# A graph layer's first sums taken into the stage that builds its count strips, each in one run of TensorE

## The chip, the cores and the metric

The kernel runs on one core of one Trainium2 chip. The metric is the device time of one execution in microseconds (us), the median of three runs. Five engines work beside each other and meet at semaphores: TensorE (PE; its weight loads are shown as PEld), VectorE (DVE), ScalarE (ACT), GpSimd (POOL) and SyncE (SP), which here only issues transfers.

## What is computed

`x` has 6250 nodes of 256 features, `src` and `dst` hold 200000 edges, sorted by `dst`. Three graph layers follow one another, then a loop of 30 steps, each with a residual sum (both parts are cut to their core here):

```python
def gnn(x, W, b, gamma, beta, src, dst):        # on the row-normalised x
    # self loops added; norm = deg^-1/2 of both ends
    for i in range(3):
        h = x @ W[i]
        h = segment_sum(h[row] * norm[:, None], col, num_segments=n) + b[i]
        x = relu(layernorm(h) * gamma[i] + beta[i])
    return x
x = x + gnn(layernorm(x), ...)
x = x + ffn(layernorm(x), ...)                  # 30 steps: tanh, silu, layernorm, matmul with W
```

## The kernel before, in words

The nodes make T = 49 tiles of 128. The sum over edges becomes matrix products: for each tile of destination nodes a *strip* of 128 x 49 x 128 counts (edges from each source to each destination) is built, and the layer's sum of a tile is 49 products of strip and `h`, accumulated in one PSUM bank. `h` is scaled by deg^-1/2 and kept as two half-precision parts, hi and lo, side by side, so that one product has 512 columns.

**The head** (L157 to L429) loads the edges and `x`, casts and stores the tables that later stages gather from, and finds where each of the 22 windows of a tile begins among the sorted edges (11 counts over a row of 1664 chunk ends at L338, a gather of 11 x 98 rows on GpSimd at L301, 11 counts of 128 at L396). It has three blocks with a barrier after each. SP issues the stores and the load of `x` in the first; row statistics (L392) and their inverse roots (L429) stand at the end.

**The strip stage** (L475 to L654) goes over the tiles with five engines in a pipeline (`pipeline`, L33: each engine runs its own copy of `stage(k, u)`, in order). For tile k, SP and GpSimd load 22 windows of 256 edges (L490); VectorE makes 0/1 tables from them, `hot_src` (L553) and six pieces of `hot_key` (L559); TensorE makes the counts in 11 groups of two windows, four products of 294 columns each (L588), into two PSUM buffers of two banks that alternate; ScalarE copies each group out into the strip (L637, L641), and TensorE may fill a buffer again once that copy is done (`win_out`). ScalarE then issues the strip's store to the table `count_tab` (L653). Beside this, TensorE counts the degrees (49 products with one column, L573), GpSimd turns them into scales (L513 to L517), and the first layer's `h` of one tile is made per step: VectorE normalises (L539), TensorE turns and multiplies (L598, L609), ScalarE and VectorE write hi and lo (L625, L533). A small block after it adds up all degrees and sets a flag (L664 to L678) that says if every edge was counted; if not, `uncounted_layers` does the layers in another way. With these inputs it is `counted_layers` (L1111) that does the work.

**The layers**, `counted_layers`, go three times over the 49 tiles. SP loads strips into four slots (L1153); TensorE does the 49 products of a tile (`sum_up`, L1168), then the turn of the tile before (L1189) and the next layer's product of the one before that (L1197). ScalarE copies the lo half out (L1230), GpSimd adds the node's own row (the self loop, L1348 and L1352), VectorE adds the hi half, scales, adds the bias and takes statistics (L1299 to L1265), GpSimd makes the root (L1354), VectorE normalises (L1310); ScalarE scales, shifts and clips (L1238) and writes the next hi (L1245), VectorE the next lo (L1330). At the end of a layer TensorE starts the next one's first tile ahead, on 46 of its 49 products. The loop of 30 steps (from L1415) follows.

Of the kernel before, what the change touches and what calls it, by code (L numbers as in the profile page):

```python
# [46 lines left out]
def build_gnn_ffn(nc, x, src, dst, gnn_w, gnn_b, gnn_gamma, gnn_beta, ffn_ln_w, ffn_ln_b, ffn_w, ffn_b, out):  # L47
# [23 lines left out]
    with root:  # L71
# [12 lines left out]
        def row(buf, t):  # L84
# [14 lines left out]
        dst_tab = dram("dst_tab", [CH, P], F32)  # L99
# [20 lines left out]
        iota_part = sb(gnn, "iota_part", [P, 1])  # L120
        ones_h = sb(gnn, "ones_h", [P, 1], F16)
# [8 lines left out]
        x_loaded, edges_loaded, params_loaded = sem("x_loaded"), sem("edges_loaded"), sem("params_loaded")  # L130
# [5 lines left out]
        thr_loaded, find, idx_made, rows_got, start_stored, start_loaded = (  # L136
            sem(s) for s in ("thr_loaded", "find", "idx_made", "rows_got", "start_stored", "start_loaded"))
        bound, bound_pe, bound_pool = sem("bound"), sem("bound_pe"), sem("bound_pool")
        fw_loaded, fw_turned, fw_dve, fw_sum = (sem(s) for s in ("fw_loaded", "fw_turned", "fw_dve", "fw_sum"))
        starts = sb(gnn, "starts", [1, W_ALL], I32)  # L140

        early = gnn.enter_context(ExitStack())
        with nullcontext(early) as ph:
# [15 lines left out]
            with nc.Block() as block:  # L159
                @block.sync  # L160
                def _(sp):
                    n_full = FULL_CB * P * P
                    n_rows = n_full + FULL_ROWS * P
                    for i, (nat, e) in enumerate(((dst_nat, dst), (src_nat, src))):
                        sp.dma_start(nat[:, 0:FULL_CB, :],
                                     e[0:n_full].rearrange("(b p e) -> p b e", p=P, e=P)).then_inc(edges_loaded, 16)
                        sp.wait_ge(pad_set, i + 1)
                        sp.dma_start(nat[0:FULL_ROWS, FULL_CB, :],
                                     e[n_full:n_rows].rearrange("(p e) -> p e", e=P)).then_inc(edges_loaded, 16)
                        sp.dma_start(nat[FULL_ROWS:FULL_ROWS + 1, FULL_CB, 0:REST],  # L170
                                     e[n_rows:E].rearrange("(p e) -> p e", p=1)).then_inc(edges_loaded, 16)

                    sp.wait_ge(part_done, 1)
                    sp.dma_start(dst_tab.rearrange("(b p) e -> p b e", p=P), dst_f[:, :, :]).then_inc(dst_stored, 16)
                    with nc.allow_non_contiguous_dma(reason="two small tables"):
                        sp.wait_ge(minmax_done, 1)
                        sp.dma_start(most_tab.rearrange("b p -> p b"), tmax[:, :]).then_inc(tabs_stored, 16)
                        sp.wait_ge(minmax_done, 2)
                        sp.dma_start(least_tab.rearrange("b p -> p b"), tmin[:, :]).then_inc(tabs_stored, 16)
                    sp.wait_ge(part_done, 2)  # L180
                    sp.dma_start(src_tab.rearrange("(b p) e -> p b e", p=P), src_f[:, :, :]).then_inc(keys_stored, 16)
# [3 lines left out]
                    sp.dma_start(state[:, 0:T - 1, :],  # L185
                                 x[0:(T - 1) * P, :].rearrange("(t p) d -> p t d", p=P)).then_inc(x_loaded, 16)
                    sp.wait_ge(pad_set, 3)
                    sp.dma_start(state[0:LAST, T - 1, :], x[(T - 1) * P:N, :]).then_inc(x_loaded, 16)

                @block.scalar  # L190
                def _(act):
                    act.wait_ge(base_made, 1)
                    act.dma_start(base_tab.rearrange("(t j) -> t j", t=T), w_base[:, :]).then_inc(base_stored, 16)
                    act.wait_ge(base_stored, 16)
                    act.dma_start(thr[:, :], base_tab.rearrange("(p g) -> p g", g=WG)).then_inc(thr_loaded, 16)
                    for i in range(L):
                        act.dma_start(w_gnn[:, i, :, :],
                                      gnn_w[i, :, :].rearrange("(k p) d -> p k d", p=P)).then_inc(params_loaded, 16)
# [3 lines left out]
                        with nc.allow_non_contiguous_dma(reason="two vectors onto partitions"):  # L202
                            for j, v in enumerate((gnn_gamma, gnn_beta)):
                                act.dma_start(cols2[:, i, j, :],
                                              v[i, :].rearrange("(k p) -> p k", p=P)).then_inc(params_loaded, 16)
                    act.dma_start(w_nat[:, :, :], ffn_w.rearrange("(k p) c -> p k c", p=P)).then_inc(fw_loaded, 16)
                    act.dma_start(fb[:, :], ffn_b.partition_broadcast(P)).then_inc(fw_loaded, 16)
                    with nc.allow_non_contiguous_dma(reason="two vectors onto partitions"):
                        act.dma_start(lnw[:, :], ffn_ln_w.rearrange("(k p) -> p k", p=P)).then_inc(fw_loaded, 16)
                        act.dma_start(lnb[:, :], ffn_ln_b.rearrange("(k p) -> p k", p=P)).then_inc(fw_loaded, 16)  # L210
                    act.wait_ge(params_loaded, 16 * 6 * L)

                @block.gpsimd
                def _(pool):
                    g = nc.gpsimd
                    g.iota(w_base[:, :], [[WIN, WPT]], base=0, channel_multiplier=P,
                           allow_small_or_imprecise_dtypes=True).then_inc(base_made, 1)
                    g.iota(iota_row[:, :], [[1, P]], base=0, channel_multiplier=0, allow_small_or_imprecise_dtypes=True)
# [15 lines left out]
                def _(dve):  # L234
# [19 lines left out]
                                           ALU.mult, ALU.add).then_inc(key_done, 1)  # L254

        with ExitStack() as ph:
            wide = sb(ph, "wide", [P, CB, WP])  # L260
# [1327 lines left out]
```

## Time and profile before

| what | us |
|---|---|
| median of three runs (4079.04 to 4081.77) | 4080.22 |
| the profiled execution | 4084.16 |
| its span, first to last instruction | 4082.3 |
| head, up to the strip stage | 0 to 146.5 |
| strip stage and flag | 146.5 to 766.7 |
| three layers | 779.5 to 2469.8 |
| loop of 30 steps | 2469.8 to 4082.3 |

The stretches are read off the timeline: the strip stage begins with the barrier after L429, the first layer with the first product at L1168. The mean granted clock of TensorE is 0.971 of full speed (2.4 GHz). Over the span TensorE is busy for 3757.9 us, VectorE 2399.4, GpSimd 1959.7, ScalarE 1635.4.

### The profile page before, as it was taken

What the parts mean: (1) busy time and instruction counts of PE and PEld (TensorE: products, weight loads), DVE (VectorE), ACT (ScalarE), POOL (GpSimd) and SP (SyncE); (2) the same over time, 40 slices, a digit from 0 to 9 for tenths busy, and PEclk for the clock granted to TensorE, in tenths of its full rate; (3) what the DMA queues carried; (4) which work ended last, traced back from release to release, by engine and by line L of the source; (5) the groups of instructions that cost most, each with busy time, mean ns of one, the idle gap of its engine ahead of it and who ended that gap; (6) DMA issues with size and microseconds to landing.
All of it is one profiled execution on the core that took longest, in us unless ns stands there. A gap on an engine that the chain in (4) does not pass through costs nothing. (4 is left out here: it accounts for less than half of the span.)

```text
span 4082.3 us, 74221 instructions
## 1 busy us (share of the span) xinstructions
PE 3757.9 (92%) x21504; PEld 2515.2 (62%) x21505; DVE 2399.4 (59%) x7167; ACT 1635.4 (40%) x2438; POOL 1959.7 (48%) x1738
## 2 busy tenths in 40 slices
PE   0378877799999999999999998999999999999999
PEld 0245545444444444444444446888888888888888
DVE  3699999422222222222455556777777777777776
ACT  0266666311111111111000005666666666666665
POOL 1466676211111111111232336777777777777776
PEclk8699999899999999999999998999999999999999
DMA  6144444433333333332545442000000000000001
GB/s 140 51 130 136 139 130 145 164 137 142 142 131 121 142 142 141 130 138 107 188 176 183 169 147 69 0 0 0 0 0 0 0 0 0 0 0 0 0 0 63
DMA packets 189523, 357.62 MB, mean 88 GB/s; under 512 B 122515, under 2 KB 164229, under 8 KB 164384
## 3 DMA queue, kind: packets, MB, share of 16 engines
q1 hardware_dynamic: 150458, 261.73, 19.4%
q10 hardware_dynamic: 26118, 93.89, 5.9%
q0 software_dynamic: 12896, 1.38, 0.7%
q8 instruction: 24, 0.39, 0.0%
q14 instruction: 27, 0.22, 0.0%
HBM read 261.99 MB, written 94.93 MB: 87 GB/s over the span
## 5 line engine op out<-in xcount | busy, mean ns | idle before, releaser
L1538 PE MATMUL h_ps<-w_scan,zt 128*128 128x256 f32 x5880 | 1409.8, 380 | 0.0
L1538 PEld LDWEIGHTS h_ps<-w_scan,zt 128*128 128x128 f32 x5880 | 1055.8, 191 | 106.8
L1168 PE MATMUL acc<-h_split,strips 128*128 128x512 f16 x4802 | 1048.3, 380 | 20.3 <-DMA strips<-count_tab 19.1
L1469 DVE SCALAR_TENSOR_TENSOR state<-h_ps,zrs,b_up 128x256 f32 (+1 forms) x1421 | 620.6, 472 | 392.8 <-PE h_ps L1538 392.7
L1504 POOL TENSOR_TENSOR h<-h,state 128x1792 f32<-128x1792 f32 x210 | 837.7, 3989 | 2.5 <-ACT h L1435 2.5
L1168 PEld LDWEIGHTS acc<-h_split,strips 128*128 128x128 f16 x4802 | 470.1, 98 | 585.7 <-DMA strips<-count_tab 13.6
L1230 ACT ACTIVATE low<-acc 128x256 f32<-128x256 f32 x147 | 56.3, 383 | 1482.6 <-PE acc L1168 1482.6
L588 PE MATMUL win_ps<-hot_key,hot_src 128*128 128x294 f16 x2156 | 383.9, 313 | 167.8 <-DVE hot_key L559 135.2
L1168 PE MATMUL acc<-state,strips 128*128 128x512 f16 x2401 | 528.0, 380 | 6.9 <-DMA strips<-count_tab 5.7
L1448 ACT ACTIVATE z<-h 128x1792 f32<-128x1792 f32 x210 | 356.7, 1698 | 413.8 <-POOL h L1504 413.8
L1299 DVE TENSOR_TENSOR total<-acc,low 128x256 f32<-128x256 f32 x147 | 62.4, 424 | 771.2 <-POOL low L1352 771.2
L1484 DVE BATCH_NORM_STATS2 zst<-z 128x6 f32<-128x256 f32 x1470 | 498.5, 409 | 7.8 <-ACT z L1448 7.8
L1528 PE MATMUL zt_ps<-ident,z 128*128 128x128 f32 x2940 | 460.4, 274 | 17.4 <-ACT z L1448 17.4
L1427 ACT ACTIVATE zt<-zt_ps 128x512 f32<-128x512 f32 x840 | 429.9, 537 | 106.6 <-PE zt_ps L1528 106.6
L1352 POOL TENSOR_TENSOR low<-low,own 128x256 f32<-128x256 f32 x147 | 106.6, 725 | 708.9 <-ACT low L1230 708.9
L1528 PEld LDWEIGHTS zt_ps<-ident,z 128*128 128x128 f32 x2940 | 376.5, 142 | 101.8 <-ACT z L1448 18.3
L1168 PEld LDWEIGHTS acc<-state,strips 128*128 128x128 f16 x2401 | 235.0, 98 | 287.5 <-issue 8.5
L637 ACT ACTIVATE strip<-win_ps 128x588 f16<-128x588 f32 (+1 forms) x539 | 334.3, 637 | 185.4 <-PE win_ps L588 173.7
L588 PEld LDWEIGHTS win_ps<-hot_key,hot_src 128*128 128x128 f16 x2156 | 191.0, 103 | 334.1 <-issue 155.5
L1435 ACT ACTIVATE h<-state 128x1792 f32 (+1 forms) x210 | 356.6, 1699 | 8.5 <-PEq L1145 8.5
L559 DVE TENSOR_TENSOR hot_key<-iota_g,key_rel 128x2352 f16<-128x2352 f16 (+1 forms) x294 | 354.2, 1272 | 0.0
L1517 POOL TENSOR_TENSOR zrs<-zve,neg_half 128x7 f32<-128x7 f32 x210 | 312.7, 1489 | 17.5
(147 smaller groups left out, 2400.8 us busy)
## 6 DMA issues: line engine op xcount, KB each, us to landing
strips<-count_tab SPq DMA_DIRECT2D x147, 1568.0 KB, 6.5
count_tab<-strip ACTq DMA_DIRECT2D x49, 1568.0 KB, 5.4
ev<-key_tab SPq DMA_DIRECT2D x686, 2.0 KB, 1.7
ev<-key_tab POOLq DMA_DIRECT2D x392, 2.0 KB, 1.9
resid_tab<-yb ACTq DMA_DIRECT2D x49, 128.0 KB, 6.6
resid<-resid_tab SPq DMA_DIRECT2D x1, 6272.0 KB, 22.4
state<-in_x_dram SPq DMA_DIRECT2D x1, 6144.0 KB
x_in<-in_x_dram ACTq DMA_DIRECT2D x48, 128.0 KB, 6.9
```

The costliest lines, as they stand in the source:

```text
L559: v.tensor_tensor(hot_key[:, g * GW:(g + n) * GW, :, :], iota_g[:, :, :, :].rearrange("p s d c -> p (s d) c").unsqueeze(1) .to_broadcast([ ...
L588: last = nc.tensor.matmul(win_ps[b][:, j, 0:KEYS], hot_src[:, u, g * GW + j, :, c], hot_key[:, g * GW + j, :, c], start=c == 0, stop=c == ...
L637: last = nc.scalar.activation(strip[:, u, :, first:first + full * WIN].rearrange("p s (j d) -> p s j d", d=WIN), win_ps[b][:, 0:full, 0:KE ...
L1168: last = nc.tensor.matmul(acc[r][:, :], strips[:, r, s * P:(s + 1) * P], h_ab[i % 2][:, s, :], start=s == 0, stop=s == T - 1)
L1427: nc.scalar.activation(zt[:, u, 4 * j:4 * j + 2 * tiles(j), :].rearrange("p a b -> p (a b)"), zt_ps[j][:, 0:n], ACT.Copy).then_inc(zt_copi ...
L1435: nc.scalar.activation(h2[:, u, :, :], scan_h[:, bass.ds(g * TS, TS), :], ACT.Tanh, scale=RES_SCALE).then_inc(tanh_done, 1)
L1448: nc.scalar.activation(z[:, w, :, :], h2[:, w, :, :], ACT.Silu, scale=RES_SCALE).then_inc(z_done, 1)
L1469: last = v.scalar_tensor_tensor(scan_h[:, bass.ds((sh % G) * TS + i, 1), :].rearrange("p a d -> p (a d)"), h_ps[j][:, a * D:(a + 1) * D], ...
L1484: last = v.bn_stats(zst[:, i, :], z[:, u, i, :])
L1504: nc.gpsimd.tensor_tensor(h2[:, u, :, :], h2[:, u, :, :], scan_h[:, bass.ds((k % G) * TS, TS), :], ALU.add).then_inc(h2_done, 1)
L1528: last = nc.tensor.transpose(zt_ps[j][:, (2 * a + c) * P:(2 * a + c + 1) * P], z[:, u, 2 * j + a, c * P:(c + 1) * P], ident[:, :])
L1538: last = nc.tensor.matmul(h_ps[j][:, a * D:(a + 1) * D], zt[:, u, 4 * j + 2 * a + c, :], w_scan[:, c, :], start=c == 0, stop=c == KC - 1)
```

## The change

The first layer's sums move from `counted_layers` (whose loops now run over layers 1 and 2 only) into the strip stage: tile t's sum is taken from the strip in SBUF, one step of TensorE after its counts. For that, `h` of all tiles must be there when the first sum begins, and with it the degrees. So the head now turns `x` tile by tile and multiplies it with a centred `w0` (TensorE and ScalarE, results in `state`), and gets the degrees from the sorted edges: for each of the 11 x 98 gathered pieces, now three chunk rows of 128 long, VectorE counts the edges of each of six nodes (11 x 6 counts of 384 elements). `dst_tab` is stored three times, shifted, for that gather. The three blocks of the head become one. The self loop is put into the strip by GpSimd (it adds the identity to the strip's own 128 columns), so that the layers lose the two additions of `own`; the counting of all edges is done by ScalarE's copies, which now give their sums out as well (`accum_out`), one more small result for each of the 12 copies. The degree products, the per-tile scales and the per-tile `h` leave the strip stage. `uncounted_layers` is fitted to the new tables.

The order on TensorE is the point named in the title: `shares` gives all 49 products of a sum to the last of the 11 groups, so that a step is 11 groups of counts (with one turn after the fifth and one product after the fourth group), then 49 products of the tile before.

The diff, cut to its core (indentation shortened):

In the head, SyncE, at its end:

```diff
+sp.wait_ge(near, WG * (WIN + 1))
+sp.dma_start(deg_tab.rearrange("t (h e) -> (t h) e", h=2),
+             degs_w[:, :, :].rearrange("p g d -> p (g d)")).then_inc(deg_stored, 16)
+sp.wait_ge(deg_stored, 16)
+sp.dma_start(degs_n[:, :], deg_tab[:, :]).then_inc(deg_loaded, 16)
+sp.dma_start(src_tab.rearrange("(b p) e -> p b e", p=P), src_f[:, :, :]).then_inc(tabs_stored, 16)
...
+    sp.dma_start(most_tab.rearrange("b p -> p b"), tmax[:, :]).then_inc(tabs_stored, 16)
+    sp.dma_start(least_tab.rearrange("b p -> p b"), tmin[:, :]).then_inc(tabs_stored, 16)
...
+sp.wait_ge(tabs_stored, 48)
```

In the head, ScalarE, behind the issues of all loads of `x` and the parameters (and between the steps the issues of eight small vectors), then TensorE's two steps of a tile:

```diff
+def raw_out(t):
+    act.wait_ge(prod, t + 1)
+    nc.scalar.activation(state[:, t, :], h_ps[:, 0:D], ACT.Copy).then_inc(raw_made, 1)
+for t in range(T):
+    act.wait_ge(x_turned, t + 1)
+    if t >= 2:
+        act.wait_ge(prod, t - 1)
+    nc.scalar.activation(xt[:, t % 2, :, :].rearrange("p c n -> p (c n)"), xt_ps[:, 0:D],
+                         ACT.Copy).then_inc(xt_copied, 1)
+    if t >= 1:
+        raw_out(t - 1)
```

```diff
+def turn(t):
+    if t % TS == 0:
+        c = t // TS
+        pe.wait_ge(x_loaded[c], 32 if c == XC - 1 else 16)
+    if t >= 1:
+        pe.wait_ge(xt_copied, t)
...
+        last = nc.tensor.transpose(xt_ps[:, c * P:(c + 1) * P], xs[:, t, c * P:(c + 1) * P], ident[:, :])
...
+def multiply(t):
+    if t == 0:
+        pe.wait_ge(w0_made, KC)
+    pe.wait_ge(xt_copied, t + 1)
+    if t >= 1:
+        pe.wait_ge(raw_made, t)
+    for c in range(KC):
+        last = nc.tensor.matmul(h_ps[:, 0:D], xt[:, t % 2, c, :], w0[:, c, :],
+                                start=c == 0, stop=c == KC - 1)
...
+for t in range(T):
+    turn(t)
+    if t >= 1:
+        multiply(t - 1)
```

In the head, VectorE, the degrees:

```diff
+v.tensor_scalar(rel[:, g % 2, :], got_row(g), thr[:, g:g + 1], 1000.0, ALU.subtract, ALU.min).then_inc(near, 1)
+dve.wait_ge(near, g * (WIN + 1) + 1)
+for d in range(WIN):
+    if d >= 1 or g >= 1:
+        dve.wait_ge(near, g * (WIN + 1) + 1 + d)
+    v.tensor_scalar(hit[:, :], rel[:, g % 2, :], float(d), None, ALU.is_equal, ALU.add,
+                    accum_out=degs_w[:, g, d:d + 1]).then_inc(near, 1)
```

In the strip stage, the shares of the 11 groups and GpSimd's steps:

```diff
+FIRST = NG - 1
...
+shares = [0] * FIRST + [T // (NG - FIRST) + (1 if j < T % (NG - FIRST) else 0) for j in range(NG - FIRST)]
...
+                    pool.wait_ge(win_out, (t + 1) * NG)
+                    own = strip[:, u, bass.ds(t, 1), :].rearrange("p a d -> p (a d)")
+                    g.tensor_tensor(own, own, ident_h[:, :], ALU.add).then_inc(loops_added, 1)
+                    if late(t, 1):
+                        pool.wait_ge(counts_kept, t + 1)
+                    g.tensor_tensor(counts_sum[:, :], counts_sum[:, :], counts[:, u, :], ALU.add).then_inc(counts_kept, 1)
...
+                    pool.wait_ge(degs_seen, 1)
+                    g.tensor_tensor(dinv[:, :], deg1[:, :], neg_half[:, :], ALU.pow).then_inc(dinv_ready, 1)
...
+                    pool.wait_ge(stat_ch, (t + 1) * 6)
+                    g.tensor_tensor(rstd[:, bass.ds(t, 1)], variance(t), neg_half[:, 0:1], ALU.pow).then_inc(tile_rstd, 1)
```

VectorE (`sum_out(t)`, with t = k - 3, is called behind the second pair of `hot_key` of tile k):

```diff
+def sum_out(t):
...
+    dve.wait_ge(low_out, t + 1)
+    if late(t, 1):
+        dve.wait_ge(xr_made, t)
+    v.tensor_tensor(total[:, :], acc_of(t)[:, 0:D], low[:, :], ALU.add).then_inc(both, 1)
+    dve.wait_ge(both, t + 1)
+    v.scalar_tensor_tensor(total[:, :], total[:, :], scale_down[:, 0, bass.ds(t, 1)],
+                           rows3[:, 0, 0, :], ALU.mult, ALU.add).then_inc(biased, 1)
...
+    v.bn_stats(row(stats6, t), total[:, :]).then_inc(stat_ch, 1)
+    statistics(dve, tiny, t * 6, t)
...
+    if isinstance(k, int) and k == 0:
+        dve.wait_ge(dinv_ready, 1)
...
+        for s in range(T):
+            dve.wait_ge(hi_made, s + 1)
+            v.scalar_tensor_tensor(h_split[:, s, D:2 * D], state[:, s, :], scale_x[:, s:s + 1],
+                                   h_split[:, s, 0:D], ALU.mult, ALU.subtract).then_inc(lo_made, 1)
```

TensorE, behind the counts of each group g:

```diff
+if is_tile(t) and late(k, 1) and shares[g]:
+    if done == 0:
+        pe.wait_ge(loops_added, t + 1)
+        if late(t, 2):
+            pe.wait_ge(both, t - 1)
+    for s in range(done, done + shares[g]):
...
+        last = nc.tensor.matmul(acc[1 - u][:, :], strip[:, 1 - u, s, :], h_split[:, s, :],
+                                start=s == 0, stop=s == T - 1)
+    done += shares[g]
+    if done == T:
+        last.then_inc(strip_done, 1)
+t = k - 4
+if g == 3 and is_tile(t):
+    pe.wait_ge(xt_copied, T + t + 1)
...
+        last = nc.tensor.matmul(h_ps[:, 0:D], xt[:, c, :], w_gnn[:, 1, c, :],
...
+t = k - 3
+if g == 4 and is_tile(t):
+    pe.wait_ge(xr_made, t + 1)
```

ScalarE, behind the copy of group g, and the copy itself:

```diff
+def store(t, u):
+    act.wait_ge(loops_added, t + 1)
...
+    t = k - 2
+    if g == 1 and is_tile(t):
+        act.wait_ge(strip_done, t + 1)
+        if late(t, 1):
+            act.wait_ge(both, t)
+        nc.scalar.activation(low[:, :], acc[u][:, D:2 * D], ACT.Copy).then_inc(low_out, 1)
+    if g == 3 and is_tile(k - 1) and late(k, 1):
+        store(k - 1, 1 - u)
+    t = k - 3
+    if g == 5 and is_tile(t):
...
+    t = k - 4
+    if g == 6 and is_tile(t):
+        act.wait_ge(prod, T + t + 1)
+        nc.scalar.activation(row(h_ab[1], t)[:, 0:D], h_ps[:, 0:D], ACT.Copy,
...
+                win_ps[b][:, 0:full, 0:KEYS].rearrange("p j (s d) -> p s j d", d=WIN), ACT.Copy,
+                accum_out=counts[:, u, g:g + 1])
```

In `counted_layers`, on every engine (GpSimd's as the example):

```diff
-    for i in range(L):
+    for i in range(1, L):
```

## Rows read from the trace of the kernel before

**Rows 1.** Windows: stretch, length, each engine's busy time, TensorE clock, DMA share, GB/s.

```profile
0.00:146.50 146.50, 10.24 (x40) 8.38 (x41) 65.18 (x150) 0.03 (x1) 28.04 (x30) 0.74 0.44 98
146.50:773.00 626.50, 483.27 (x4853) 304.61 (x4853) 565.68 (x647) 385.83 (x736) 399.23 (x540) 0.92 0.43 130
773.00:1356.70 583.70, 571.54 (x2685) 279.28 (x2685) 146.72 (x488) 74.56 (x192) 93.79 (x147) 0.99 0.38 139
```

**Rows 2.** Timeline of the head: start, length, engine, line, operation [idle before].

```profile
41.82 15.65 SPq L188 DMA_DIRECT2D state<-in_x_dram  x1
58.00 1.48 DVE L332 COPY wide<-tmax 128x1274 f32<-128x1274 f32 x1 [37.38 <-PEq L159]
...
111.59 16.10 DVE L392 BATCH_NORM_STATS2 stats<-state 128x6 f32<-128x256 f32 x49
...
137.96 8.18 POOL L429 TENSOR_TENSOR rstd<-mv,neg_half 128x49 f32<-128x49 f32 x1 [34.81 <-DVEq L435]
```

**Rows 3.** Lines L338 and L396, VectorE counting: times min/median/max, first and last start.

```profile
L338 DVE TENSOR_SCALAR_CACHE_REDUCE junk<-most_ps,thr x11: 1949/1951/1952, 64.5 to 84.4; 98x1664 f32<-98x1664 f32 x11
...
L396 DVE TENSOR_SCALAR_CACHE_REDUCE junk<-got,thr x11: 327/346/347, 127.6 to 132.4; 98x128 f32<-98x128 f32 x11
L396 DVE DVE_READ_ACCUMULATOR junk<-got,thr x11: 80/83/83, 127.9 to 132.6; 98x1 f32 x11
```

**Rows 4.** DMA in the first 60 us: rate in 1.5 us slices, one issue.

```profile
GB/s 0 107 302 283 311 303 170 259 235 326 364 161 40 80 29 52 14 12 133 107 49 48 57 85 116 144 219 363 351 363 387 384 354 349 347 346 348 348 349 349
...
chunk_least<-tmin SPq DMA_DIRECT2D x1, 6.5 KB, 26.9
```

**Rows 5.** Lines L553, L618 and L490 of the strip stage, as in Rows 3.

```profile
L553 DVE TENSOR_TENSOR hot_src<-iota_row_g,src_row x49: 3082/3084/3086, 157.4 to 743.1; 128x5632 f16<-128x5632 f16 x49
...
L618 ACT ACTIVATE degs<-deg_ps x49: 166/166/171, 179.8 to 759.0; 128x1 f32 x44, 128x1 f32<-128x1 f32 x5
...
L490 POOL DMA_DIRECT2D ev<-key_tab x392: 534/534/649, 149.2 to 732.7; - x196
```

**Rows 6.** Timeline of the strip stage: first tile, then one in the middle.

```profile
160.41 7.23 DVE L559 TENSOR_TENSOR hot_key<-iota_g,key_rel 128x2352 f16<-128x2352 f16 x6
...
503.22 0.47 ACT L625 ACTIVATE h_split<-c_h_ps,scale_up 128x256 f32 x1 [0.73 <-issue]
503.88 0.91 PEld L588 LDWEIGHTS win_ps<-hot_key,hot_src 128*128 128x128 f16 x8 [2.26 <-issue]
...
504.62 1.21 ACT L637 ACTIVATE strip<-win_ps 128x588 f16<-128x588 f32 x2 [0.93 <-PE win_ps L588]
...
506.08 0.66 ACT L637 ACTIVATE strip<-win_ps 128x588 f16<-128x588 f32 x1 [0.24 <-PE win_ps L588]
...
510.75 2.61 ACT L637 ACTIVATE strip<-win_ps 128x588 f16<-128x588 f32 x4
```

**Rows 7.** Timeline of one tile of the first layer's sums.

```profile
825.30 0.38 ACT L1230 ACTIVATE low<-acc 128x256 f32<-128x256 f32 x1 [10.10 <-PE acc L1168]
...
825.58 0.80 ACT L1238 ACTIVATE xt<-xt_ps,cols 128x128 f32<-128x128 f32 x2
...
825.97 10.46 PEld L1168 LDWEIGHTS acc<-h_split,strips 128*128 128x128 f16 x49
...
829.47 0.75 DVE L1310 TENSOR_SCALAR xr<-total,mv,rstd 128x256 f32<-128x256 f32 x1 [0.66 <-POOL rstd L1354]
...
836.54 0.36 PEld L1189 LDWEIGHTS xt_ps<-ident,xr 128*128 128x128 f32 x2
```

**Rows 8.** Timeline between the strip stage and the first sums.

```profile
779.50 23.30 PE L1168 MATMUL acc<-h_split,strips 128*128 128x512 f16 x98 [13.55 <-DMA strips<-count_tab]
```

**Rows 9.** Windows of 4 and 6 us in the strip stage.

```profile
514.00:518.00 4.00, 1.01 (x6) 0.66 (x7) 4.00 (x3) 0.78 (x3) 3.67 (x3) 0.91 0.89 350
518.00:524.00 6.00, 6.00 (x70) 3.98 (x69) 5.59 (x8) 3.25 (x5) 4.28 (x9) 0.50 0.27 41
```

**Rows 10.** Line L515 of GpSimd in the strip stage, as in Rows 3.

```profile
L515 POOL TENSOR_TENSOR dinv<-deg,neg_half x49: 538/1504/3417, 180.3 to 759.5; 128x1 f32 x44, 128x1 f32<-128x1 f32 x5
```

More of the change, by code:

```diff
@@ new lines, in _ @@
+                    for g in range(WG):
+                        if g >= 1:
+                            dve.wait_ge(find, WG + g)
+                        v.tensor_scalar(junk[0:WP, 0:P], got_row(g)[:, 0:P], thr[:, g:g + 1], None, ALU.is_lt, ALU.add,
+                                        accum_out=rest[:, g:g + 1]).then_inc(find, 1)
+                    dve.wait_ge(find, 2 * WG)
+                    v.scalar_tensor_tensor(start_f[:, :], whole[:, :], float(P), rest[:, :], ALU.mult, ALU.add).then_inc(rest_found, 1)
@@ L565, in _ @@
+                    v.tensor_scalar(flags[:, 1:2], total_ps[0:1, 1:2], float(E + T * P), None, ALU.is_equal).then_inc(flag_made, 1)
+                    dve.wait_ge(flag_made, 2)
+                    v.tensor_tensor(flag[:, :], flags[:, 0:1], flags[:, 1:2], ALU.mult).then_inc(flag_made, 1)
                 @block.tensor
                 def _(pe):
-                    def degrees(t, u):
-                        pe.wait_ge(win_out, (t + 1) * NG)
-                        if late(t, 2):
-                            pe.wait_ge(deg_out, t - 1)
-                        for s in range(T):
-                            last = nc.tensor.matmul(deg_ps[u][:, 0:1], strip[:, u, s, :], ones_h[:, :], start=s == 0, stop=s == T - 1)
-                        last.then_inc(deg_made, 1)
@@ L576, in stage @@
                     def stage(k, u):
-                        if is_tile(k):
-                            for g in range(NG):
+                        done = 0
+                        for g in range(NG):
+                            if is_tile(k):
                                 if g == 0:
@@ L681, in build_gnn_ffn @@
+                            other(k, u, g)
+                        if isinstance(k, int) and k == 0:
+                            act.wait_ge(scales_made, L + 1)
+                            for s in range(T):
+                                nc.scalar.activation(h_split[:, s, 0:D], state[:, s, :], ACT.Copy,
+                                                     scale=scale_x[:, s:s + 1]).then_inc(hi_made, 1)
+                    pipeline(act, T, 6, 2, stage)
         strips = sb(h_stack, "strips", [P, RING, T * P], F16)
@@ L1207, in _ @@
                         with act.If(counted(act) == 1):
-                            for i in range(L):
+                            for i in range(1, L):
                                 h_out = h_ab[(i + 1) % 2]
```

734 lines of the change are left out of this document (390 added, 344 removed).

## The prediction

> **What bounds the kernel now.** I read the windows by stage first. In the strip stage VectorE is busy for 565.7 of 626.5 us and TensorE for 483.3; in the first layer TensorE is busy for 571.5 of 583.7 us and VectorE for 146.7 [rows 1]. The two stages have different limits, so work of the one can lie beside work of the other. In the strip stage `hot_src` starts 49 times between 157.4 and 743.1, a tile every 12.20 us (585.7 / 48) [rows 5], and a tile takes VectorE 565.7 / 49 = 11.5 us. In the layer the 49 weight loads of a sum pace the products: from 825.97 to the turn at 836.54, 10.57 us a sum [rows 7]. With turn and product a tile there costs 583.7 / 49 = 11.9 us [rows 1]. Before and after the change the other two layers and the loop of 30 steps are the same; they end the span behind 1356.7, and I take them as unchanged (2 us less, since the first layer's last turns and products no longer stand between them).
>
> The profiled execution took 4084.2 us, 3.9 over the median of 4080.2. The sum is made against the former, and 3.9 is taken off at the end.
>
> **The period of the new stage.** The two things that were 12.2 and 11.9 us apart in time are now done by one TensorE in strict order: 11 groups of counts (the window run W), then 49 products (the sum run S). As all products stand behind the last group, ScalarE's copies have nothing to do while the sum runs (two PSUM buffers, both filled within W), and TensorE waits for copies while W runs. So the period is W + S; it would only be their maximum if the products were spread between the groups.
>
> S is 10.57 us [rows 7], at full clock.
>
> W goes by ScalarE. From the first group's weights (503.88) to the first copy (504.62) is 0.74 us; a copy takes 0.66; the copy that ended at 505.28 gave its buffer back, and the next copy from it began at 506.08, 0.80 later; and three copies and a short one take 2.61 us from 510.75, so some 0.73 between starts when nothing else holds them, which is (0.66 + 0.80) / 2, the loop of two buffers [rows 6]. In the new stage the eleventh group needs the buffer that the ninth copy frees, so W holds nine copies, and then 0.6 until the last group is through (0.22 of hand-off and half of the 0.91 for eight weight loads [rows 6]). Between the copies ScalarE now also does: the lo half 0.38, relu 0.80 (both [rows 7]), the next hi 0.47, and the issue of the store, which holds it for some 0.6 (0.73 of "issue" idle stands at 503.22 [rows 6]): 2.25 us. While it does these, TensorE refills both buffers, so they cost their own length. TensorE's turn (0.36 [rows 7]) and product stand in its own waits between groups, behind those same 2.25 us, and cost nothing; without that cover about 0.5.
>
> New on each copy is `accum_out`, and the trace shows no ScalarE instruction that gives out a sum. Bounds: nothing, if the sum is taken on the way; 0.25 us, if a further instruction as long as ScalarE's shortest (0.166 [rows 5]) follows with a hand-off. VectorE's like for it, the read of its accumulator, takes 0.083 [rows 3]. I take 0.125, the mean of 0.083 and 0.166. At 0.125 a copy (0.785) is about as long as the buffer loop allows ((0.785 + 0.80) / 2 = 0.79), so 0.1 more is left for waits. W = 0.74 + 9 x 0.785 + 2.25 + 0.6 + 0.1 = 10.75, and the period 21.32 us. With no cost of the sums the buffer loop still holds: W = 9.98, period 20.55. With 0.25: 11.78 and 22.35.
>
> The other engines fit. VectorE loses `xr` of the input and keeps the rest, 11.5 us, and gets the sum's end, at most the 3.8 us from `low`'s end to `xr` [rows 7]: 15.3 of 21.3 us. GpSimd issues eight loads (8 x 0.534 [rows 5]) and has three small operations a tile in place of three others; beside VectorE's half-precision work such a one took between 0.54 and 3.42 us [rows 10], so at most 14.6. Its addition of the identity is waited for by ScalarE's store, behind which all later copies queue, and by the sum; both come over 10 us after the last copy of that tile.
>
> **The clock.** TensorE was granted 0.91 in a stretch of 4 us in which it was busy for 1.01, and 0.50 (1.2 of 2.4 GHz) in the 6 us behind it [rows 9]: it slows down after long idleness. The new W has no such hole, only short waits of about 0.3 us in each group. I therefore take full clock. The Trainium skill ("TensorE: Matmul & The Clock Gate", section "A second HAM failure mode: psum-queue depth-cycling") reports a kernel whose short idle times between groups, from cycling through PSUM banks, made the clock swing between its levels. By that rule this change's window run is just such a pattern, and the time would be that of the first rival; no row here shows a drop from short waits alone.
>
> **The head.** The 146.5 us before [rows 1] hold a wait of 37.4 us of VectorE at the first barrier, for the load of `x` [rows 2]: the two small tables of 4-byte pieces keep the DMA at 12 to 80 GB/s for 12 slices, 18 us (one lands after 26.9), before `x` comes at 350 GB/s [rows 4]. With one block and these stores put last, VectorE goes on to the search at 22 and ends it at 22 + 11 x 1.95 = 43.6 [rows 3]. Parameters until about 50, statistics 16.1 [rows 2], 11 counts at a spacing of 0.48 (5.3) [rows 3], some 9 of small work (what is left of its 65.2 busy us [rows 1]): 80. Then the degrees: a count over 384 instead of 128 elements costs 0.48 + 256 x 1.045 ns = 0.75 (slope from 1951 and 346 ns over 1536 elements [rows 3]); 11 x (0.65 + 6 x 0.75) = 56.6, so 136.6. If half precision counts as fast as `hot_key` is made (7.23 us for 5.5 x 2352 elements, 0.56 ns each [rows 6]) it is 42. Store and load back, 3; then the two small tables, now uncovered, since the block waits for them: about 18 [rows 4]. The strip stage starts at 158.5 instead of 146.5: 12 later. TensorE's and ScalarE's 49 tiles of `x` lie beside it: 0.36 + 0.38 + 0.38 [rows 7] and hand-offs, some 1.5 a tile, from 43 to 117; at 1.2 GHz to 162, so the start lies between 148 and 172.
>
> **Start and end of the stage.** As before, 10.9 us to the first `hot_src` and 21.1 to the end of the first `hot_key` [rows 5, 6]. The root of all degrees (8.18, like that of [rows 2]) lies behind GpSimd's first loads, to about 22; then 49 hi and lo, 0.47 each [rows 6], ScalarE and VectorE side by side, 21; tile 1's keys, `hot_src` and `hot_key` 11, hand-offs 1.5; first sum 10.6: 67 us in all. Then 47 periods; the last sum 11.6; low, statistics, root, turn, product, hi, lo up to TensorE's product for the flag 9.7 (4.9 of it seen in [rows 7]); and the wait of TensorE for the first strip of the next layer, 13.55 [rows 8].
>
> Sum: 158.5 + 67 + 47 x 21.32 (1002.0) + 11.6 + 9.7 + 13.6 = 1262.4 against 1356.7, so -94.3; with the 2 us, -96.3. 4084.2 - 96.3 - 3.9 = **3984**. Of its unknowns the copies' sums move it by -36 to +48 (47 x 0.77, 47 x 1.03), the head by -10 to +14, the store's issue (0.41 to 0.73) by -9 to +6: 3929 to 4052.
>
> **Rivals.**
> *The clock falls in each window run* (slower). Place: TensorE, every tile. A sum begun cold cost 23.30 - 2 x 10.57 = 2.16 us [rows 8] more; first and last group take twice as long, +0.9; and the buffer loop gets 0.47 longer, +0.25 on each of nine copies, +2.2. 5.3 x 47 = 247: 4231. The point is about 2.05 us a tile: the cold start alone already takes the gain away. For it: TensorE is idle for some 40% of W. Against: in the whole strip stage, idle for 23%, it still had a mean of 0.92 [rows 1], with drops behind long holes. Chance 0.09.
> *The sums of the copies are dear*, 0.25 to 0.4 each. Every further 0.1 is 42 us: 4032 to 4095, no gain from 0.37 on. For it: nothing in the trace excludes it; against: both short rows are below [rows 3, 5]. Chance 0.08.
> *GpSimd is late*, its slowed operations [rows 10] hold up the store and with it the copies behind: each us late is 47 us, 1 to 2 us make 4031 to 4078. Against: the over 10 us of room. Chance 0.07. That the runs would not be serial, TensorE going on with windows while a sum waits, its order excludes.
>
> **How the numbers follow.** My case has 0.76 and all of 3929 to 4052. The range 3920 to 4062 leaves out the first rival (0.09), half of the second, a third of the third and a little of my own. A measurement of this kernel tells some 0.2%, 8 us, from no change. Faster: 0.76 + 0.045 + 0.045; the same: 0.02; slower: 0.09 + 0.025 + 0.015.
>
> **What would show it.** Right: a period of about 21.3 us between starts of `hot_src`, TensorE's 49 products in one stretch of 10.6 us, no copy of a strip while it lasts but the last two or three, idle times in W that end with ScalarE's copies, VectorE idle for a quarter. Wrong: a granted clock of 0.5 in W or at the start of a sum; copy starts over 0.9 us apart; a stage start far from 158; or TensorE waiting for VectorE or GpSimd in the steady state.

## The result

The changed kernel took 3921.55 us (median of four runs, 3920.5 to 3925.9) against 4080.99 us of the kernel before: ratio 0.961, 95% interval 0.9593 to 0.9627. The forecast was 3984, faster, with a range from 3920: the time lies inside it by 1.5 us, and below the 3929 at which the forecast's own case ended. The gain is 159 us and not 96; the difference comes from one term of the sum, the period of the new stage, and the other terms nearly cancel.

The profiled execution took 3925.9 us, its span is 3924.2. First the windows by stage, with the columns of [rows 1]: the steady part of the new stage, one window run and one sum run out of it, and the stage's last tiles up to the next layer.

```profile
226.40:1164.00 937.60, 869.96 (x4644) 442.81 (x4643) 634.39 (x970) 413.45 (x1312) 328.91 (x491) 1.00 0.27 83
605.10:614.50 9.40, 8.01 (x51) 4.63 (x50) 6.75 (x12) 7.67 (x23) 2.04 (x3) 1.00 0.48 173
614.50:625.00 10.50, 10.50 (x51) 4.81 (x50) 7.08 (x10) 1.14 (x6) 5.86 (x10) 1.00 0.09 3
1164.00:1202.20 38.20, 18.51 (x78) 10.40 (x76) 7.02 (x27) 4.75 (x12) 1.10 (x2) 0.72 0.25 95
```

In these 47 periods TensorE is busy for 870 of 938 us and VectorE for 634; the old strip stage and the old layer took 626.5 and 583.7 us for all 49 tiles [rows 1]. In the window run (9.4 us) ScalarE is busy for 7.67 and TensorE's matmuls, whose ends are modelled, for 8.01, but its weight loads for only 4.63; which of the two sets the pace there the timelines below show. In the sum run (10.5 us) TensorE works without a gap and ScalarE for 1.1. The granted clock is 1.00 in the first three windows. The period is read from `hot_src` in the view of its line, which answers to [rows 5]:

```profile
L708 DVE TENSOR_TENSOR hot_src<-iota_row_g,src_row x49: 3082/3084/3085, 165.9 to 1117.6; 128x5632 f16<-128x5632 f16 x49
```

From the first tile to the last it is 951.7 us; one tile in the middle begins 19.96 us behind the one before (605.10 and 625.06 in the next view). By the terms of the sum, predicted and measured:

| term | predicted us | measured us |
|---|---|---|
| start of the new stage | 158.5 | 153.1 |
| from there to the end of the first sum | 67 | 73.3 |
| 47 periods | 47 x 21.32 = 1002.0 | 47 x 19.95 = 937.8 |
| the last sum | 11.6 | 11.7 |
| the last tiles, up to TensorE's product for the flag | 9.7 | 13.0 |
| TensorE's wait for the next layer's first strip | 13.6 | 13.3 |
| first product of the next layer | 1262.4 | 1202.2 |
| from there to the end | 2723.6 | 2722.0 |

The first product came 60 us earlier than forecast: 64 less by the period, and 4 more by all other terms together. The period is the sum of its two halves, as forecast: in the timeline of TensorE's weight loads, 49 loads follow each other in one stretch, the next window run begins as they end, and the sum of the next tile stands behind its eleventh group:

```profile
614.57 10.37 PEld L786 LDWEIGHTS f_acc<-h_split,strip 128*128 128x128 f16 x49
625.06 1.10 PEld L774 LDWEIGHTS win_ps<-hot_key,hot_src 128*128 128x128 f16 x8
626.80 0.38 PEld L774 LDWEIGHTS win_ps<-hot_key,hot_src 128*128 128x128 f16 x4 [0.64 <-ACT strip L857]
627.44 0.38 PEld L774 LDWEIGHTS win_ps<-hot_key,hot_src 128*128 128x128 f16 x4 [0.26 <-ACT strip L857]
627.86 0.75 PEld L797 LDWEIGHTS f_h_ps<-w_gnn,f_xt 128*128 128x128 f32 x4
628.63 0.58 PEld L774 LDWEIGHTS win_ps<-hot_key,hot_src 128*128 128x128 f16 x4
...
630.38 0.38 PEld L774 LDWEIGHTS win_ps<-hot_key,hot_src 128*128 128x128 f16 x4 [0.42 <-ACT strip L857]
631.13 0.38 PEld L774 LDWEIGHTS win_ps<-hot_key,hot_src 128*128 128x128 f16 x4 [0.37 <-ACT strip L857]
632.47 0.38 PEld L774 LDWEIGHTS win_ps<-hot_key,hot_src 128*128 128x128 f16 x4 [0.96 <-ACT strip L857]
633.48 0.38 PEld L774 LDWEIGHTS win_ps<-hot_key,hot_src 128*128 128x128 f16 x4 [0.63 <-ACT strip L857]
634.12 0.38 PEld L774 LDWEIGHTS win_ps<-hot_key,hot_src 128*128 128x128 f16 x4 [0.26 <-ACT strip L857]
634.53 2.38 PEld L786 LDWEIGHTS f_acc<-h_split,strip 128*128 128x128 f16 x12
```

Sum run: 614.57 to 625.06, 10.49 us (10.57 forecast). Window run: 625.06 to 634.53, 9.47 us, where 10.75 was forecast; TensorE waits for copies for 3.54 us of it. ScalarE's timeline of the same tile shows its make-up:

```profile
626.00 0.66 ACT L857 ACTIVATE strip<-win_ps 128x588 f16<-128x588 f32 x1 [10.36 <-PE win_ps L774]
626.56 0.19 ACT L857 ACTIVATION_READ_ACCUMULATOR strip<-win_ps 128x1 f32 x1
626.65 0.65 ACT L857 ACTIVATE strip<-win_ps 128x588 f16<-128x588 f32 x1
...
627.28 0.38 ACT L827 ACTIVATE f_low<-f_acc 128x256 f32<-128x256 f32 x1
627.54 0.67 ACT L857 ACTIVATE strip<-win_ps 128x588 f16<-128x588 f32 x1
...
628.19 0.66 ACT L857 ACTIVATE strip<-win_ps 128x588 f16<-128x588 f32 x1
628.32 0.34 ACTq L818 DMA_DIRECT2D count_tab<-strip  x1
...
629.58 0.66 ACT L857 ACTIVATE strip<-win_ps 128x588 f16<-128x588 f32 x1 [0.64 <-PE win_ps L774]
...
630.33 0.66 ACT L857 ACTIVATE strip<-win_ps 128x588 f16<-128x588 f32 x1
...
630.98 0.80 ACT L836 ACTIVATE f_xt<-f_xt_ps,cols 128x128 f32<-128x128 f32 x2
631.66 0.67 ACT L857 ACTIVATE strip<-win_ps 128x588 f16<-128x588 f32 x1
...
632.65 0.68 ACT L857 ACTIVATE strip<-win_ps 128x588 f16<-128x588 f32 x1
...
633.28 0.69 ACT L857 ACTIVATE strip<-win_ps 128x588 f16<-128x588 f32 x1
```

A copy starts 0.65 us behind the one before (626.00, 626.65), with the read of its accumulator between them. Where a start comes later, something stands before it: `low` takes 0.24 more (626.65 to 627.54), the relu 0.68 (630.33 to 631.66), the next hi 0.34 (631.66 to 632.65). The store's issue at 628.32 lies beside a copy and delays none. But the fifth copy starts 1.39 us behind the fourth, waiting 0.64 for TensorE: the product's four weight loads (627.86, 0.75) stand before the fifth group's. How much of the 0.74 over a copy's 0.65 is the product's, the experiments show.

The accumulator read is an instruction of its own, in the view of the copy's line:

```profile
L857 ACT ACTIVATION_READ_ACCUMULATOR strip<-win_ps x539: 193/202/246, 172.3 to 1154.3; 128x1 f32 x180
```

It takes 0.20 us, longer than the 0.166 of [rows 5] on which the upper bound of 0.25 rested; yet it starts 0.1 before the copy ends and the next copy starts 0.1 behind its start (626.00, 626.56, 626.65), so it moves the next start by far less than its length.

In the head, the last stores and the end of the block (the idle time in brackets is VectorE's):

```profile
129.62 1.03 SPq L268 DMA_DIRECT2D chunk_most<-tmax  x1
...
130.70 2.65 SPq L269 DMA_DIRECT2D chunk_least<-tmin  x1
...
153.16 0.18 DVE L671 TENSOR_SCALAR first_key<-iota_row 128x22 f32<-128x22 f32 x1 [22.01 <-PEq L231]
```

The view of the DMA has the time from the issue to the landing of both (the last number):

```profile
chunk_most<-tmax SPq DMA_DIRECT2D x1, 6.5 KB, 15.0
chunk_least<-tmin SPq DMA_DIRECT2D x1, 6.5 KB, 21.9
```

The degrees were done at 127.5, and then the two tables of 4-byte pieces held the block's end: they landed at 144.6 and 152.6, while the source table, issued at 129.2, had landed by 133.7. VectorE stands still for 22.0 us, up to 153.16. The count itself, the line of the 66 counts, took

```profile
L506 DVE TENSOR_SCALAR_CACHE_REDUCE hit<-rel x66: 552/553/554, 84.0 to 126.9; 98x384 f16<-98x384 f16 x66
L506 DVE DVE_READ_ACCUMULATOR hit<-rel x66: 81/83/85, 84.5 to 127.4; 98x1 f32 x66
```

so the 66 with their 11 preparations end 43.9 us after 83.5, and not after 56.6.

### The profile page after: what moved, and what is told of

Read it like the earlier page. It is cut to its first block and busy times, and to the rows that moved or that the text cites. A ratio compares the mean times of both kernels' runs of the same rounds, so it can differ in the third digit from the quotient of the medians.

```text
span 3924.2 us, 68205 instructions
## 1 busy us (share of the span) xinstructions
PE 3684.0 (94%) x19110; PEld 2441.8 (62%) x19111; DVE 2408.5 (61%) x7268; ACT 1661.4 (42%) x3026; POOL 1702.6 (43%) x1398
## 5 line engine op out<-in xcount | busy, mean ns | idle before, releaser
L1363 PE MATMUL acc<-state,strips 128*128 128x512 f16 x2401 | 529.0, 380 | 13.3 <-DMA strips<-count_tab 13.3
L1363 PE MATMUL acc<-h_split,strips 128*128 128x512 f16 x2401 | 521.0, 380 | 6.6 <-DMA strips<-count_tab 5.4
L786 PE MATMUL f_acc<-h_split,strip 128*128 128x512 f16 x2401 | 526.1, 379 | 0.0
L714 DVE TENSOR_TENSOR hot_key<-iota_g,key_rel 128x2352 f16<-128x2352 f16 (+1 forms) x294 | 373.7, 1314 | 235.8 <-PE win_ps L774 235.8
L774 PE MATMUL win_ps<-hot_key,hot_src 128*128 128x294 f16 x2156 | 364.2, 298 | 135.5 <-DVE hot_key L714 65.8
L1425 ACT ACTIVATE low<-acc 128x256 f32<-128x256 f32 x98 | 37.6, 383 | 1000.1 <-PE acc L1363 1000.1
L1697 PEld LDWEIGHTS zt_ps<-ident,z 128*128 128x128 f32 x2940 | 375.4, 141 | 101.7 <-ACT z L1617 17.5
L1523 POOL TENSOR_TENSOR rstd<-mv,neg_half 128x1 f32 (+1 forms) x98 | 53.8, 549 | 872.0 <-DVE mv L582 872.0
L1363 PEld LDWEIGHTS acc<-h_split,strips 128*128 128x128 f16 x2401 | 235.3, 98 | 292.0 <-issue 9.0
L786 PEld LDWEIGHTS f_acc<-h_split,strip 128*128 128x128 f16 x2401 | 234.7, 98 | 275.2
```

Source lines behind the costliest of these rows:

```text
L714: v.tensor_tensor(hot_key[:, g * GW:(g + n) * GW, :, :], iota_g[:, :, :, :].rearrange("p s d c -> p (s d) c").unsqueeze(1) .to_broadcast([ ...
L774: last = nc.tensor.matmul(win_ps[b][:, j, 0:KEYS], hot_src[:, u, g * GW + j, :, c], hot_key[:, g * GW + j, :, c], start=c == 0, stop=c == ...
L786: last = nc.tensor.matmul(acc[1 - u][:, :], strip[:, 1 - u, s, :], h_split[:, s, :], start=s == 0, stop=s == T - 1)
L1363: last = nc.tensor.matmul(acc[r][:, :], strips[:, r, s * P:(s + 1) * P], h_ab[i % 2][:, s, :], start=s == 0, stop=s == T - 1)
L1697: last = nc.tensor.transpose(zt_ps[j][:, (2 * a + c) * P:(2 * a + c + 1) * P], z[:, u, 2 * j + a, c * P:(c + 1) * P], ident[:, :])
```

## The experiments

All are edits of the changed kernel. The kernel before took 4082.4 us beside the spread products, the copies without sums, the product behind the sixth group and the tables, and 4081.0 beside the other four; ratios are to it.

**Products spread over the groups.**

```diff
-        FIRST = NG - 1
+        FIRST = 2
```

> FIRST = 2: the 49 products of a sum are spread over the groups 3 to 11 instead of standing behind the last. Theory (window run and sum run lie one behind the other, and in the window run TensorE waits for ScalarE's copies): the copies now lie beside products, and a tile costs about TensorE's own work, 44 x 0.10 + 0.75 + 0.27 + 10.5 = 15.9 us, with the first two groups still copy-bound 16.5 to 17.5 instead of 19.95: 47 x 2.5 to 3.4, that is 115 to 160 us less, 3760 to 3806. Rival (the period is set by a chain through VectorE, GpSimd and the store, not by the order on TensorE): the period stays over 19, and the time over 3875.

3822.5 us, ratio 0.9365 (0.935 to 0.9381): 99 us less than the changed kernel. The order on TensorE is what sets the period, and the rival is out. The expected time was too low all the same: the period is 17.96, not 16.5 to 17.5. The steady part's window and TensorE's weight loads of some groups:

```profile
226.40:1075.00 848.60, 833.22 (x4668) 469.07 (x4666) 630.80 (x979) 438.05 (x1309) 285.18 (x490) 1.00 0.30 93
```

```profile
612.26 0.58 PEld L774 LDWEIGHTS win_ps<-hot_key,hot_src 128*128 128x128 f16 x4
612.88 0.88 PEld L786 LDWEIGHTS f_acc<-h_split,strip 128*128 128x128 f16 x5
613.87 0.58 PEld L774 LDWEIGHTS win_ps<-hot_key,hot_src 128*128 128x128 f16 x4
...
617.22 0.38 PEld L774 LDWEIGHTS win_ps<-hot_key,hot_src 128*128 128x128 f16 x4 [0.64 <-ACT strip L857]
```

TensorE is busy for 833 of 849 us, so it is the bound now. But most groups that follow products take 0.58 us for their four weight loads, one that follows a wait 0.38 (617.22), and nine groups now follow products. Added up over one tile of this timeline, from load to load, the eleven groups take 6.3 us where the expectation had 4.4, the 49 products 9.8 where it had 10.5, product and turn 1.2 where it had 1.0, and the wait at 617.22 (for the first copy) 0.64: 17.95. Why a group behind other work takes 0.2 longer was not tried.

**Copies without sums.** The counting of all edges is left out, and the flag's first condition is always true.

```diff
-                                    win_ps[...].rearrange(...), ACT.Copy,
-                                    accum_out=counts[:, u, g:g + 1])
+                                    win_ps[...].rearrange(...), ACT.Copy)
```

> The strip's copies give out no sums (the counts are set to zero and the flag's first comparison is always true; the check of all edges is left out). Theory: a copy with its accumulator read takes 0.65 from start to start, without it 0.55, but the loop of the two PSUM buffers (0.73) then holds most copies, so only a part of 9 x 0.10 comes back: 5 to 20 us less than 3921. Rival 1 (copies pace the run entirely): 47 x 0.9 = 42 less, 3879. Rival 2 (the read costs nothing): 3921 within 4.

3893.6 us, ratio 0.9542 (0.9526 to 0.9558): 28 less, between the theory's 5 to 20 and the 42 of full pacing. The period is 19.42 us (610.07 to 629.49) instead of 19.96, so the sums cost 0.54 us a tile, 0.06 for each of nine copies, and 25 of the 28 us. In ScalarE's timeline

```profile
629.49 1.21 ACT L858 ACTIVATE strip<-win_ps 128x588 f16<-128x588 f32 x2 [10.54 <-PE win_ps L775]
...
632.88 1.41 ACT L858 ACTIVATE strip<-win_ps 128x588 f16<-128x588 f32 x2 [0.73 <-PE win_ps L775]
```

the first pair takes 1.21 us, the second copy starting 0.55 behind the first; a pair that the buffer loop holds takes 1.41, a spacing of 0.75. Without the read a copy is faster where it may be, and some copies run into the loop of the two buffers: both theories held a part.

**The product behind the sixth group.**

```diff
-                            if g == 3 and is_tile(t):
+                            if g == 5 and is_tile(t):
```

> The one product of the next layer stands behind the sixth group instead of the fourth. Theory: behind the fourth nothing of ScalarE covers it, since the store's issue does not hold ScalarE up (copy starts 0.65, then 1.39 us apart, 0.64 of it waiting for TensorE); behind the sixth the relu (0.8) covers it. 0.5 to 0.73 a tile: 24 to 34 us less, 3887 to 3897. Rival (0.75 us of TensorE cost the same in any place of the window run): 3921 within 5.

3909.8 us, ratio 0.9582 (0.9566 to 0.9598): 12 less, not 24 to 34. ScalarE's timeline, then TensorE's weight loads:

```profile
620.25 0.67 ACT L857 ACTIVATE strip<-win_ps 128x588 f16<-128x588 f32 x1
...
621.16 0.66 ACT L857 ACTIVATE strip<-win_ps 128x588 f16<-128x588 f32 x1 [0.15 <-PE win_ps L774]
...
621.91 0.66 ACT L857 ACTIVATE strip<-win_ps 128x588 f16<-128x588 f32 x1
...
622.77 0.81 ACT L836 ACTIVATE f_xt<-f_xt_ps,cols 128x128 f32<-128x128 f32 x2
623.47 0.66 ACT L857 ACTIVATE strip<-win_ps 128x588 f16<-128x588 f32 x1
```

```profile
621.08 0.47 PEld L774 LDWEIGHTS win_ps<-hot_key,hot_src 128*128 128x128 f16 x4
621.58 0.75 PEld L797 LDWEIGHTS f_h_ps<-w_gnn,f_xt 128*128 128x128 f32 x4
```

From the fourth copy to the fifth it is now 0.91 instead of 1.39, so 0.48 came back. But the relu starts at 622.77, behind a copy that ends at 622.57, and the next copy starts 1.56 behind the sixth instead of 1.33: 0.23 is given back. The relu overwrites what the product reads (`xt` has one buffer) and waits for it in the code; moved behind the sixth group, the product ends only then. In the tile before, the profile names this wait (0.17 us ahead of the relu at 603.07, until the product), and 0.30 is given back there. So 0.18 to 0.25 us a tile are left; the period is 19.77 us instead of 19.96, 9 of the 12 us. The 0.26 by which 0.91 still exceeds a copy's 0.65 is not the product's: TensorE waits there for the third copy's buffer (0.54 us, up to 620.42), the loop of the two buffers.

**The product behind the second group**, where TensorE waits for the first copy in any case.

```diff
-                            if g == 3 and is_tile(t):
+                            if g == 1 and is_tile(t):
```

> The one product of the next layer stands behind the second group instead of the fourth. There TensorE waits anyway (0.64 us, until the first copy has given a buffer back), and the relu comes long after it. Theory (what the product costs is its 0.75 less the idle time of TensorE at its place; behind the sixth group it saved 0.48 of a wait but made the relu, which overwrites what the product reads, wait for it): 0.5 to 0.65 us a tile, 24 to 31 less than 3921, 3890 to 3897. Rival (the loop of the two buffers gives the time back at a later copy): over 3908, as with the sixth group.

3915.2 us, ratio 0.9589 (0.9573 to 0.9605): 6 less, the rival. The product's loads, then ScalarE's timeline, of the end of one window run and the start of the next:

```profile
618.85 0.75 PEld L797 LDWEIGHTS f_h_ps<-w_gnn,f_xt 128*128 128x128 f32 x4
```

```profile
601.37 0.65 ACT L857 ACTIVATE strip<-win_ps 128x588 f16<-128x588 f32 x1
...
602.27 0.66 ACT L857 ACTIVATE strip<-win_ps 128x588 f16<-128x588 f32 x1 [0.16 <-PE win_ps L774]
...
619.30 0.65 ACT L857 ACTIVATE strip<-win_ps 128x588 f16<-128x588 f32 x1
...
620.57 0.66 ACT L857 ACTIVATE strip<-win_ps 128x588 f16<-128x588 f32 x1 [0.25 <-PE win_ps L774]
```

The fifth copy starts 0.90 us behind the fourth (601.37, 602.27) and not 1.39, but the third now starts 1.27 us behind the second (619.30, 620.57) instead of 0.89, waiting 0.25 for TensorE. The idle time at that place is the hand-off between the two engines, and the product and the slower group behind it reach beyond it. So the product delays the copies by 0.48 us a tile behind the fourth group, by 0.23 to 0.30 behind the sixth and by 0.38 behind the second; none of the three places hides it. A likely reason is that two buffers leave no store of filled groups for ScalarE to live on; no run with more buffers shows it.

**The tables ahead of the degrees.**

```diff
+sp.dma_start(src_tab..., src_f[:, :, :]).then_inc(tabs_stored, 16)
...
 sp.wait_ge(near, WG * (WIN + 1))
...
-sp.dma_start(src_tab..., src_f[:, :, :]).then_inc(tabs_stored, 16)
```

(the two small tables likewise).

> The store of the source table and of the two tables of 4-byte pieces is issued ahead of the wait for the degrees instead of behind it. Theory: their 22 us then lie beside the 44 us in which VectorE counts the degrees, and the block ends about 1 us behind the degrees' return (131.2) instead of at 153.1: 20 to 22 us less, 3900. Rival (VectorE's or GpSimd's later steps of the start hold the first sum anyway): 3921 within 5.

3899.6 us, ratio 0.9557 (0.9541 to 0.9573): 22 less, as the theory had it. VectorE's first step of the stage:

```profile
130.49 0.18 DVE L671 TENSOR_SCALAR first_key<-iota_row 128x22 f32<-128x22 f32 x1 [0.41 <-PEq L231]
```

The block ends at 130.5 instead of 153.2. The two small tables take about as long as before (13.3 and 19.0 us to landing, against 15.0 and 21.9), and lie beside the counting.

**Products behind the last five groups** (`FIRST = 6`).

> FIRST = 6: the products stand behind the last five groups, ten each. Theory: the time falls with every group whose copy lies beside products; five of the eleven do, against nine with FIRST = 2 (17.96 us a tile) and none in the changed kernel (19.95): 18.6 to 19.1 us, 40 to 65 less than 3921, 3856 to 3881. Rival (it is enough that some products stand apart; TensorE's work sets the end): 3822 to 3835.

3842.5 us, ratio 0.9412 (0.9396 to 0.9428): 79 less, more than the 40 to 65. The rule of so much a group was wrong: of TensorE's 3.54 us of waits in a window run of the changed kernel, 2.22 stand ahead of the last four groups (631.13 to 634.12), two of which wait for copies that the relu and the hi delay (0.96 and 0.63). To cover those gives more than to cover the first ones. The period, 18.33 us, is 1.63 shorter, of the 2.00 that the spread over nine groups gives.

**All three together**, with products behind the last nine groups and, in a second kernel, behind the last ten (`FIRST = 1`).

> FIRST = 2, the tables stored ahead of the wait for the degrees, and the product behind the second group, all three. Theory (the three lie in different places): 99 for the spread, 22 for the head, and again some 25 to 30 for the product, since with FIRST = 2 TensorE still waits 0.64 us ahead of the third group: 3770 to 3777. Rival (with the products spread TensorE has no idle time left to fill, so the product's place gives nothing): 3797 to 3802.

> As the run before, but FIRST = 1: products stand behind the second group already. Theory: the wait ahead of the third group is gone without the product's help, so only what is left of TensorE's idle time comes back: 0 to 10 us less than with FIRST = 2. Rival: the sum now begins before GpSimd has added the identity to the strip (0.45 us behind the last copy), TensorE waits for it in each tile, and the time is 10 to 30 longer than with FIRST = 2.

3779.8 us (ratio 0.9258, 0.9243 to 0.9273) and 3779.9 us (0.926, 0.9245 to 0.9276). 142 us less than the changed kernel: 99 and 22, and 21 for the product's place if the other two add up, a little under the 25 to 30 expected. The period, 17.46 us against the 17.96 of the spread kernel, gives 23. The steady part of the first:

```profile
200.00:1000.00 800.00, 799.03 (x4532) 455.95 (x4530) 627.89 (x962) 433.00 (x1281) 285.66 (x490) 1.00 0.31 95
```

TensorE is busy for 799 of 800 us. There the product does fill idle time; the wait ahead of the third group is gone. With `FIRST = 1` nothing more comes back, and TensorE waits for GpSimd only three times, 1.6 us in all. Both are faster than the kernel before and than the changed one.

## Why the prediction went as it did

**The mechanism** held: one TensorE, two runs one behind the other, the period their sum, ScalarE's copies idle in the sum run and, but for the product, the bound in the window run. The spread kernel shows it from the other side. One step beside it did not hold: that the period would be the maximum of the two runs if the products were spread. Spread, it is 17.96 and at best 17.46 us, where the longer run is 10.5; both runs are work of the same TensorE, and spreading only fills its waits.

**The step that was mis-sized** is the window run: 10.75 forecast, 9.47 measured, 1.28 x 47 = 60 us.

| term of the window run | predicted us | measured us |
|---|---|---|
| up to the first copy | 0.74 | 0.94 |
| nine copies | 9 x 0.785 = 7.07 | 9 x 0.65 = 5.85 |
| ScalarE's other work | 2.25 | 1.26 |
| the product on TensorE | 0 | 0.48 |
| waits of the buffer loop | 0.1 | 0.34 |
| from the last copy to the end | 0.6 | 0.60 |

- *Nine copies at 0.785.* They cost 0.65. The 0.125 for the sum was close (0.10 over the bare 0.55 of the second experiment); the 0.66 under it was not. It is a copy's length, and copies that follow directly overlap. [Rows 6] show it, two copies in 1.21 us, a start spacing of 0.55, an overlap of 0.11; I used only the length. Nine times the 0.135 is 1.2 us. The Trainium skill ("ScalarE: Activation LUTs", section "What ACT_TABLE_LOAD costs") states that ScalarE's instructions back to back overlap by some 93 ns. The trace agrees nearly: it is 0.11 here.
- *2.25 us of ScalarE's other work.* `low`, relu and hi cost 0.24, 0.68 and 0.34, each 0.12 to 0.14 under the length that the sum took, as they overlap their neighbours too; the store's issue, 0.6 in the sum, costs nothing, as it lies beside a copy.
- *The product, at nothing.* The cover that I named was ScalarE's other work, and behind the fourth group there is only the store's issue, which holds nothing up. 0.48 us came back when the product was moved, about the 0.5 that the prediction gave for the case without cover.
- *The buffer loop.* It holds the fifth and the sixth copy, for 0.26 and 0.10. The forecast's lowest case, 9.98 with sums that cost nothing, let this loop hold the copies; nine at its 0.73 would make 10.16, and most copies followed at 0.65, so even this case was too long.
- *The end.* 0.6 is what it took, though the parts named for it, 0.22 and half of 0.91, make 0.68.
- *The first copy.* The first two groups, directly behind the sum's products, take 1.10 us for their eight weight loads, where [rows 6] have 0.91 behind a wait.

The 4 us that are left of the period's 64 are the sum run, 0.08 us a tile shorter. That the time still fell inside the range is luck: the forecast's own case, with all its unknowns at their lowest, ended at 3929, and the measured time lies 7 us below that, in the 9 us by which the range went further down without a reason of its own.

**The clock.** It stayed at 1.00 in 938 us of waits of 0.3 to 1.0 us between groups, with a sum run of 10.5 us without a gap between any two window runs. The first rival is out. The Trainium skill ("TensorE: Matmul & The Clock Gate", section "A second HAM failure mode: psum-queue depth-cycling") reports a kernel whose short idle times between groups, from cycling through PSUM banks, made the clock swing. For this pattern of waits the trace does not agree with it.

**The other rivals.** The sums are not dear (0.06 a copy), and no row shows TensorE or the store waiting for GpSimd. Its two additions took 0.83 and 0.74 us in a tile in the middle (635.80 and 636.60 in the timeline), beside the sum run.

**The head.** Its errors were not of one sign. The count of the degrees began at 83.5 and not 80. It took 43.9 us and not 56.6, near the lower bound of 42: a count took 0.553, where 0.346 and the slope of [rows 3] make 0.61, and the next began 0.60 after it began (83.97, 84.57 in the timeline), where the spacing of 0.48 and the slope had made 0.75. Most of the error is the hand-off. From there to the stage's start it took 25.6 us, where the sum has 21.9 (its terms 3 and 18 make 21, and the start 157.6 instead of 158.5). The two tables held the end for 22 us in this execution, and for 19.0 to 19.4 in five of the other runs whose head is the same, against 18 forecast; the 12 slices that the 18 was counted from reach 133 GB/s in [rows 4], and not 80. The step that their cover was gone was right, and the experiment with the tables ahead of the degrees puts it back. In those five runs the stage began at 149.2 to 151.5 and not 153.1; so the head holds 1.6 to 3.9 of the 4.3 us by which the profiled execution lies over the median.

**Start and end of the stage.** The first sum ended 6.3 us later after the stage's start than forecast. The forecast let the 49 hi parts begin with the end of the root, 22 us into the stage. The root took 10.7 us instead of 8.2, and the scales made from it were done at 178.2, 25.1 us into the stage; but ScalarE began the hi parts 27.8 us into it, directly behind the last copy of the first tile's strip (180.66), which stands before them in its order:

```profile
180.89 19.64 ACT L871 ACTIVATE h_split<-state,scale_x 128x256 f16<-128x256 f32 x49
```

From the end of the lo parts to the first product it was 14.9 us and not 12.5. The last tiles take 3.3 longer, since their last products and hi and lo parts come one after another with TensorE mostly idle between them, and the clock falls: after 4 us in which TensorE was busy for 1.29 it was granted 0.61 from 1180 to 1184 and 0.50 (1.2 GHz) from 1184 to 1188, and the last two products took 1.73 and 2.05 us instead of 1.03, about half of the 3.3.

## What to carry to other kernels

When two stages with different bounds are merged on one engine, the order on that engine decides how much of its waits for other engines the second stage's work fills: here a tile takes 19.95 us with the products in one run, 17.96 with them spread, and 17.5 with the last idle time filled. It does not come down to the longer of the two runs, as both are work of that engine. Price a chain of equal instructions by the spacing of their starts in the trace, not by the length of one; and before an edit is costed at nothing, check in the rows that the named cover really holds the engine up. Stores that nobody in the stage needs go where some other engine is still counting, not behind the last wait.

## What the runs showed that was not expected

- A sum that ScalarE gives out is an instruction of its own of 0.20 us, which moves the next copy by 0.10 at most and by 0.06 on the mean of nine.
- Four weight loads of a group take 0.38 us behind a wait and 0.58 directly behind other products; with the products spread the eleven groups of a tile take 6.3 us, where 4.4 was expected.
- The two tables of 4-byte pieces take 13.0 to 15.0 and 18.8 to 21.9 us to land in the changed kernel and its variants. They hold up the head's block for 19 to 22 us where it waits for them alone, and cost nothing beside the degree counts (149.2 to 153.2 against 130.5 us for the block's end).
